# P times V in two lists of matmuls, with the projection and the logits between them and V last in a step

### What is the reference?

```python
def attention(x, encoder_output, mask, WQ, WK, WV, WO):      # x: layer-normed, (128, 64, 128), 16 heads of 8
    q, k, v = (split_heads(a @ W) for a, W in ((x, WQ), (encoder_output, WK), (encoder_output, WV)))
    scores = jnp.einsum('bhqd,bhkd->bhqk', q, k) / SQRT_DK
    scores = jnp.where(m != 0, NEG, scores)                  # causal, and some query rows masked
    attn = jax.nn.softmax(scores, axis=-1)
    return jnp.einsum('bhqk,bhkd->bqhd', attn, v).reshape(b, s, d) @ WO
x = x + jnp.tanh(g_xattn[0]) * attention(layernorm(x), ctx, mask, WQ, WK, WV, WO)
x = x + jnp.tanh(g_ffn[0]) * moe(layernorm(x))   # 8 experts, top 2, and one shared expert
```

### What was edited?

P times V, one list of 128 matmuls at the end of a step, becomes two lists of 64, one per tile. TensorE's order in a step was: scores, turn PH, turn units w and v, turn PL, Q and K, ranks, WO, logits, V, P times V (high, low). It is now: scores, turn PH, turn units w and v, Q and K, turn PL, P times V high, ranks, WO, logits, P times V low, V. The high list waits for the copies of bank M0's former contents (`at_out`, `x2t_out`). ScalarE's copies follow: the turned PL (c = 2, 3) are copied after Q and K rather than before the turned units w and v.

```diff
@@ TensorE, step
                         last.then_inc(turned, 1)
-                    if is_unit(u):
-                        pe.wait_ge(exp_done, 2 * u + 2)
-                        pe.wait_ge(filled, u + 1)
-                        for half in range(2):
-                            pe.wait_ge(pt_out, 4 * u + 1 + half)
-                            turn(u, PL, half)
                     if is_unit(e):
...
                         nc.tensor.matmul(M1[:, UTOK:2 * UTOK], WK, XCT[:, e % 2, 1, :], start=True, stop=True).then_inc(qk_ready, 1)
                     if is_unit(u):
+                        pe.wait_ge(exp_done, 2 * u + 2)
+                        pe.wait_ge(filled, u + 1)
+                        for half in range(2):
+                            pe.wait_ge(pt_out, 4 * u + 1 + half)
+                            turn(u, PL, half)
+                    if is_unit(u):
+                        if is_unit(w):
+                            pe.wait_ge(at_out, w + 1)
+                        if is_unit(v):
+                            pe.wait_ge(x2t_out, v + 1)
+                        pe.wait_ge(pt_out, 4 * u + 2)
+                        pe.wait_ge(v_out, 4 * (u + 1))
+                        p_v(u, 1)
                         pe.wait_ge(pt_out, 4 * u + 4)
...
                         inner_ahead(1)
+                    if is_unit(u):
+                        p_v(u, 0).then_inc(pv_ready, 1)
                     if is_unit(e):
                         pe.wait_ge(qk_out, e + 1)
...
                         last.then_inc(v_ready, 1)
-                    if is_unit(u):
-                        pe.wait_ge(v_out, 4 * (u + 1))
-                        p_v(u)
@@ ScalarE, step
                     if is_unit(u):
-                        for c in range(4):
+                        for c in range(2):
                             p_out(u, c)
...
                         copy(QK[:, 1:3, :] if e % 2 else QK[:, 0:3:2, :], M1.rearrange("p (a c) -> p a c", a=2)).then_inc(qk_out, 1)
+                    if is_unit(u):
+                        for c in (2, 3):
+                            p_out(u, c)
                     if is_unit(i):
                         soften(i)
```

More of the change, by code:

```diff
@@ L422, in turn, with p_v @@
                     last.then_inc(t_ready, 1)
[L424 to L435, removed]
+                def p_v(u, t):
+                    for hp in range(HEADS // 2):
+                        for b in range(UB):
+                            q = slice(32 * b, 32 * b + 32)
+                            o = 128 * (hp % 4) + 32 * b
+                            c = (t * (HEADS // 2) + hp) * VW
+                            last = nc.tensor.matmul(M0[q, c:c + VW], PT[:, 2 * (1 - t) + hp // 4, o:o + 32],
+                                                    VX[:, u % VBUFS, b // 2, b % 2, hp, :], start=True, stop=True,
+                                                    tile_position=(0, 32 * b), skip_group_check=True)
+                    return last
                 def ranks(g):
```

### Where does the old version spend its time?

One profiled execution on the slowest core, in us unless ns is written; L12 is line 12 of the kernel. 1 busy time (PEld: TensorE's weight loads), 2 busy tenths in 40 slices (PEclk: granted clock), 3 DMA queues, 4 the chain that ended last, 5 costly groups with the idle time before them and its releaser, 6 DMA issues. The chain is left out here.

```text
span 628.5 us, 21772 instructions
## 1 busy us (share of the span) xinstructions
PE 487.5 (78%) x8743; PEld 409.6 (65%) x8743; DVE 414.8 (66%) x1224; ACT 322.9 (51%) x773; POOL 325.9 (52%) x452
## 2 busy tenths in 40 slices
PE   3788898899878889898764578999999999993000
PEld 2566777777767667676653467898888889883000
DVE  4558787788868788687762463765676666653076
ACT  2557667677667677676550222555555555552000
POOL 0011125755665655656667650677767776677100
PEclk9899999999999999999996698999999999997555
DMA  4221322424324332332211459557666666611398
GB/s 157 78 71 41 99 68 79 129 84 119 88 76 127 94 107 84 92 115 60 72 48 48 135 143 307 155 185 207 199 198 203 203 204 197 200 55 50 105 385 329
DMA packets 61188, 84.79 MB, mean 135 GB/s; under 512 B 11008, under 2 KB 36736, under 8 KB 60928
## 3 DMA queue, kind: packets, MB, share of 16 engines
q1 hardware_dynamic: 49648, 60.47, 31.9%
q0 software_dynamic: 8704, 17.97, 8.4%
q10 hardware_dynamic: 2736, 4.96, 2.1%
HBM read 52.82 MB, written 24.28 MB: 123 GB/s over the span
## 5 line engine op out<-in xcount | busy, mean ns | idle before, releaser
L996 POOL DMA_INDIRECT expert_results<-YW,XB x144 | 138.1, 959 | 74.7 <-ACT YW L703 40.0
L944 POOL DMA_INDIRECT routed_rows<-STAGE,IDX x128 | 127.2, 994 | 41.8 <-issue 35.1
L618 ACT ACTIVATE PT<-BANKS 128x512 f32<-128x512 f32 x128 | 69.7, 594 | 35.1 <-PE BANKS L421 34.8
L703 ACT ACTIVATE YW<-YB,XB 128x128 f32<-128x128 f32 x144 | 46.0, 390 | 58.9 <-DVE YB L929 49.9
L957 POOL TENSOR_TENSOR VE<-MV,EPSV 128x4 f32<-128x4 f32 (+1 forms) x35 | 6.8, 194 | 133.2 <-DVE MV L739 126.1
L421 PE MATMUL BANKS<-CST,LATE 128*128 128x128 f32 x512 | 69.7, 279 | 2.6 <-issue 1.5
L744 DVE TENSOR_REDUCE MX<-BANKS 128x16 f32<-128x1024 f32 x32 | 39.2, 1224 | 48.0 <-PE BANKS L406 47.9
L668 ACT ACTIVATE STAGE<-X,NB,RS 128x128 f32<-128x128 f32 x64 | 28.1, 486 | 76.0 <-POOL RQ L972 52.3
L421 PEld LDWEIGHTS BANKS<-CST,LATE 128*128 128x128 f32 x512 | 55.1, 141 | 13.6 <-issue 10.4
L432 PE MATMUL BANKS<-VX,PT 128*32 128x18 f32 x4096 | 49.8, 188 | 17.2 <-issue 17.1
L432 PEld LDWEIGHTS BANKS<-VX,PT 128*32 128x32 f32 x4096 | 43.9, 110 | 22.4 <-issue 17.6
(11 more groups left out here) (113 smaller groups left out, 1035.6 us busy)
## 6 DMA issues: line engine op xcount, KB each, us to landing
LATE<-in_experts SPq DMA_DIRECT2D x72, 257.0 KB, 2.9
XB<-routed_rows SPq DMA_DIRECT2D x72, 130.0 KB, 3.0
XCT<-in_inputs_t SPq DMA_DIRECT2D x32, 256.0 KB, 3.6
YC<-expert_results SPq DMA_DIRECT2D x32, 256.0 KB, 5.6
X<-in_x SPq DMA_DIRECT2D x32, 128.0 KB, 3.6
LATE<-QK SPq DMA_DIRECT2D x128, 32.0 KB
out<-X ACTq DMA_DIRECT2D x16, 256.0 KB, 5.4
STAGE<-STAGE SPq DMA_DIRECT2D x7, 512.0 KB, 3.9
```

What stands on the lines that cost most here:

```text
L618: return nc.scalar.activation(dst, src, ACT.Copy)
L703: nc.scalar.activation(YW[:, (j - 1) % 2, p, a, :], YB[:, p, a, :], ACT.Copy, scale=XB[:, (j - 1) % SLOTS, p, a, DIM:DIM + 1]).then_inc(yw ...
L944: nc.gpsimd.indirect_dma_start(routed[:, :], bass.IndirectOffsetOnAxis(ap=IDX[:, g.buf, s, t:t + 1], axis=0), STAGE[:, g.buf, s, t, :], No ...
L996: nc.gpsimd.indirect_dma_start(results[:, :], bass.IndirectOffsetOnAxis(ap=XB[:, b, p, a, DIM + 1:DIM + 2].bitcast(i32), axis=0), YW[:, b ...
```

### How long did it take before?

| | before |
|---|---|
| time, median of 3 (lowest to highest) | 632.21 us (630.55 to 632.89) |
| profiled execution: its time, its span | 630.34 us, 628.5 us |
| TensorE busy, of the span | 487.5 us (78%) |
| VectorE busy | 414.8 us (66%) |
| ScalarE busy | 322.9 us (51%) |
| GpSimd busy | 325.9 us (52%) |
| from 100 to 300 us (in the loop): TensorE, VectorE, ScalarE, GpSimd busy | 176.6, 159.0, 140.5, 121.3 us |
| P times V: 4096 matmuls, mean | 188 ns |

### Faster or slower?

The kernel now needs 2.0% less time.

The changed kernel takes 618.69 us (median of 9 runs, 616.47 to 623.35), the kernel before 631.69 us (10 runs, 629.4 to 634.45); the ratio is 0.9804 with a 95% interval of 0.9771 to 0.9838. The span of the profiled execution falls from 628.5 to 615.1 us, by 13.4 us.

What follows compares the result with a forecast made beforehand. TensorE was taken to bound the loop; 0.1 us a step from the stop and 0.2 from the gaps, capped near 0.3, were counted as 0.2 net, 6 us over 32 steps: 626 us, range 616 to 636.

Steps and rivals of the forecast that it cites:

- TensorE sets the pace in the loop: From 100 to 300 us TensorE is busy for 176.6 of 200 us, VectorE for 159.0.
- a quarter of the gaps would go: In P times V and the scores, a quarter of the idle time without a releaser goes: 0.2 us a step.
- The sum: Over the loop's 32 steps, 0.2 us net a step gives 6 us, so 626 us.
- The 0.1 us a step from the stop ahead of WO: Half of P times V fills TensorE's 0.24 us stop before WO, leaving some 0.1 us: gain 0.1 us a step.
- The cap of 0.3 us a step: Round through LM, statistics and normalization takes about 8.8 us before, 9.2 after, against 9.5 a step: gain capped near 0.3.
- VectorE's LM, its step with the logits, would wait a little for them: WO and logits end 0.4 to 0.6 us later; LM, which started 0.27 us after them, waits a little.
- The way in which it could end slower: Gaps merely move and the longer round limits steps under 9 us: 0.2 us a step, about 638 us; slower has 0.22.

### Why was the prediction right in direction and too small?

The main cause: the change broke one list of 128 small matmuls into two of 64 with about 1 us of large ones between, so that TensorE stands still less often for its own instructions. Its idle time in the loop for which the profile shows no releaser, called gaps here, fell from 30.0 to 13.5 us, and the kernel by 13.0 us (631.69 to 618.69). The gaps stand where TensorE has run through one 16 KB packet of its instruction queue and the next is not ready: all 31 of the kernel before are a whole number of 256 of TensorE's records apart, give or take one, and end 1.2 to 1.6 us after a packet landed. That the count of instructions makes them shows in the kernel before with half as many, wider matmuls in P times V's list (its attention comes out another): the list as long in time and in one piece, but 605.45 us and no gap.

- That TensorE sets the pace in the loop was right. The time followed TensorE's idle time, gaps and stops together, in the other kernels measured.
- The step that failed by size: that a quarter of the gaps would go, 0.2 us a step. 55% went, 16.5 us or 0.52 us for each of 32 steps. No row stood behind the quarter; the prediction had the place of the gaps, among many small matmuls, and not their cause. The packets of the instruction queue were in the trace: about half of those in the loop have a gap that ends 1.2 to 1.6 us after their landing. What stands between the two lists matters: with V alone there in the old order, about 0.65 us, the gaps were 21.3 us; in the new order with WO and the logits, about 1.0 us, 13.5; with WO, the logits and V, about 1.5 us, 9.7.
- The sum was short by its own terms as well: 0.1 us for the stop and 0.2 us for the gaps make 0.3 us a step, and 0.2 was counted, with no figure for what takes the rest.
- The 0.1 us a step from the stop ahead of WO, where TensorE waits for ScalarE to empty bank T[1], was about right: 8.2 to 4.8 us over the loop, with the ranks. It was no net gain: waits for the division and for the normalized unit grew by 5.6 us ahead of their turning. With the two lists joined again in the new order the kernel took 649.9 us: the stops for T[1] grew from 4.8 to 30.9 us and the gaps from 13.5 to 31.2 us, while the waits for the division and the normalized unit went from 6.2 to 0.2 us. That order is only worth having with the high list in it.
- The cap of 0.3 us a step was too low. It came from the round from one step's normalization on ScalarE through the copies of PT, WO, the logits, LM and the statistics to the next normalization, put at 8.8 us before and 9.2 after. In the changed kernel it measured 8.84 us (normalization at 208.91 and 217.75 us in two ordinary steps), and in the old order 8.56 us, in the shortest ordinary steps of the kernel with half the instructions in a list as long. So it grew by 0.28 us where 0.4 had been added, from a start 0.24 us lower than put, and against the mean step of 9.46 us before it left 0.62 us; from the first copy of PT to WO the step shown took 3.16 us (209.81 to 212.97), against 2.92 before (208.42 to 211.34). The steps fell by 0.43 us in the mean, 9.46 to 9.03. The round is now near, which shows in the 3.9 us that TensorE waits for the normalized unit.
- That VectorE's LM, its step with the logits, would wait a little for them was right: in the changed loop LM and OP, with which VectorE starts after WO and logits, wait 17.6 us for them, 4.9 us before. It was no loss in all: VectorE hardly waits for P times V any more (0.9 us in place of 11.7), and for TensorE altogether 49.8 us, 64.5 before.
- The way in which it could end slower, that the gaps only move elsewhere, did not come about: 31 packets with a gap behind them became 14.
- V last in a step is no part of the gain. Alone it changed nothing (630.09 us, gaps 29.1 us), and with V put back between the logits and the low list the changed kernel took 614.29 us, its gaps 9.7 us. The two intervals, 0.9664 to 0.9776 for that and 0.9771 to 0.9838 for the change, barely overlap.

What stays open: why a gap ends 1.2 to 1.6 us after the landing and not sooner, and by which rule a packet is asked for. In the kernel before a packet that ends a gap is begun between 0.4 us before and 5.1 us after TensorE passed the last such place, with 28 to 129 matmuls left to the gap. So the count gives the places where a gap can stand, one every 256 records, but not which of them get one. Two forecasts made without that rule went wrong in size: V moved behind the whole list was to take the gaps of the scores away and left 8.3 of 11.5 us, and V between the two lists was to leave 12 us of gaps and left 21.3.

### What carries over to other kernels?

Idle time without a releaser inside long lists of small matmuls is to be held against the packets of the instruction queue before it is priced. If the gaps follow packets, and stand a whole number of packets' instructions apart (256 records here), the list is short of instructions, and there are two ways out: put large matmuls, which are due anyway, between parts of the list, or do the list's work in fewer, wider instructions where the computation allows it. The second was measured here only in kernels that compute another attention. A reordering that frees such a slot may make a stop of its own elsewhere, so look at what fills it.

### What did the runs show of the hardware?

TensorE's instruction stream is a cost here: 69 packets of 16 KB in the kernel before, of which about half of those in the loop cost some 1 us each, 30 us or 5% of the span. The packets of the loop take 0.9 to 1.6 us each (median 1.24 us before, 1.09 after). The Trainium skill, in "Runtime: NRT & Kernel Launch", section "Instruction fetch mechanics", says that an engine's instructions come in blocks of 16 KiB, 256 instructions each, and that crossing into the next block costs one bump of the DMA queue's tail, "mostly hidden". The trace agrees with the block: the packets have 16 KB, and the gaps stand 256 records or a multiple of it apart. That the cost is hidden does not hold in this kernel's dense lists, and the measurement decides: 29.9 us of gaps behind 31 packets.

A matmul of 36 columns, 32 wide in weights and four of them side by side in the array, went through the list about as fast as one of 18: in one step 64 took 0.77 us, as 64 of the narrow ones took 0.74 us. With 108 columns 64 took 1.69 us. So between 18 and 36 columns the number of instructions sets the time of this list, by their pace when they are there and by their fetch when they are not.
